# Projections and gate work of an attention chunk in another order

## The edit

The order within a chunk is changed, and no operation is added or removed. Projections run as f, k, then q, v in place of q, k, v, f. Exp and Ln of f, the two matmuls over spf and the four Exp activations of the decays are now emitted before the projections of q and v; the three SiLU activations come after. The dcrow matmuls stand behind q and v on TensorE, the transposes of K behind those and behind the SiLUs, and the copy of K transposed is the last VectorE instruction of the part, with a mark of its own, ktb. All of this is one function now, emitted ahead of chainB of the chunk before, which stood between emit_A2a and emit_A2b.

```diff
-                    for j in range(4):
-                        for dc in range(8):
-                            i = t.matmul(out=ps_q[:, j * 128:(j + 1) * 128],
-                                         lhsT=wq_b[:, dc * 512 + j * 128:dc * 512 + (j + 1) * 128],
-                                         rhs=xnTs(dc), start=(dc == 0), stop=(dc == 7))
-                    S.inc(i, "pe")
-                    for dst_ps, wsb in ((ps_k, wk_b), (ps_v, wv_b), (ps_f, wf_b)):
+                    for dst_ps, wsb in ((ps_f, wf_b), (ps_k, wk_b)):
                         for dc in range(8):
...
                         S.inc(i, "pe")
-                mk_proj_hist[gi] = S.val("pe")
-                slot_proj[pp] = mk_proj_hist[gi]
-                mk_proj = mk_proj_hist[gi]
+                mk_fk = S.val("pe")
 
                 @block.scalar
-                def _(sc, mk_proj=mk_proj, sl2=sl2):
-                    S.wait(sc, "pe", mk_proj)
+                def _(sc, mk_fk=mk_fk):
+                    S.wait(sc, "pe", mk_fk - 1)
                     i = sc.activation(out=etmp[:], in_=ps_f[:], func=AF.Exp, scale=-1.0)
                     S.guard(sc, i, "sc")
                     i = sc.activation(out=spf[:], in_=etmp[:], func=AF.Ln, bias=1.0)
-                    S.guard(sc, i, "sc")
-                    sc.activation(out=QTb[:, sl2:sl2 + 512], in_=ps_q[:], func=AF.Silu)
-                    sc.activation(out=Kb[:], in_=ps_k[:], func=AF.Silu)
-                    i = sc.activation(out=Vb[:, sl2:sl2 + 512], in_=ps_v[:], func=AF.Silu)
                     S.inc(i, "sc")
...
                 @block.tensor
-                def _(t, mk_silu=mk_silu,
-                      mk_chg=M.get(c - 1, {}).get("atm0", 0)):
-                    S.wait(t, "sc", mk_silu)
-                    S.wait(t, "dv", mk_chg)
-                    for j in range(4):
-                        i = t.matmul(out=ps_m1[:, j * 128:(j + 1) * 128],
-                                     lhsT=Kb[:, j * 128:(j + 1) * 128], rhs=identb[:],
-                                     start=True, stop=True)
-                    S.inc(i, "pe")
+                def _(t, mk_spf=mk_spf, mk_pst=M.get(c - 1, {}).get("st", 0)):
+                    S.wait(t, "sc", mk_spf)
+                    S.wait(t, "dv", mk_pst)
                     t.matmul(out=ps_g[:], lhsT=utones[:], rhs=spf[:],
                              start=True, stop=True)
                     i = t.matmul(out=ps_m2[0:1, 0:512], lhsT=ones_col[:], rhs=spf[:],
                                  start=True, stop=True)
                     S.inc(i, "pe")
...
                     i = sc.activation(out=etmp[:], in_=spf[:], func=AF.Exp, scale=-0.125)
                     S.inc(i, "sc")
                 M[c]["dd"] = S.val("sc")
...
+                @block.tensor
+                def _(t, pp=pp, xnTs=xnTs):
+                    for j in range(4):
+                        for dc in range(8):
+                            i = t.matmul(out=ps_q[:, j * 128:(j + 1) * 128],
+                                         lhsT=wq_b[:, dc * 512 + j * 128:dc * 512 + (j + 1) * 128],
+                                         rhs=xnTs(dc), start=(dc == 0), stop=(dc == 7))
+                    S.inc(i, "pe")
+                    for dc in range(8):
+                        i = t.matmul(out=ps_v[:], lhsT=xnTs(dc),
+                                     rhs=wv_b[:, dc * 512:(dc + 1) * 512],
+                                     start=(dc == 0), stop=(dc == 7))
+                    S.inc(i, "pe")
...
                     S.inc(i, "pe")
                 mk_dc = S.val("pe")
 
+                @block.scalar
+                def _(sc, mk_proj=mk_proj, sl2=sl2):
+                    S.wait(sc, "pe", mk_proj)
+                    sc.activation(out=QTb[:, sl2:sl2 + 512], in_=ps_q[:], func=AF.Silu)
+                    sc.activation(out=Kb[:], in_=ps_k[:], func=AF.Silu)
+                    i = sc.activation(out=Vb[:, sl2:sl2 + 512], in_=ps_v[:], func=AF.Silu)
+                    S.inc(i, "sc")
...
-                    v.tensor_copy(out=KTb[:, sl2:sl2 + 512], in_=ps_m1[:])
                     v.tensor_copy(out=dccol[:], in_=ps_m2[:, 0:4])
...
                 M[c]["st"] = S.val("dv")
+
+                @block.tensor
+                def _(t, mk_silu=mk_silu,
+                      mk_chg=M.get(c - 1, {}).get("atm0", 0)):
+                    S.wait(t, "sc", mk_silu)
+                    S.wait(t, "dv", mk_chg)
+                    for j in range(4):
+                        i = t.matmul(out=ps_m1[:, j * 128:(j + 1) * 128],
+                                     lhsT=Kb[:, j * 128:(j + 1) * 128], rhs=identb[:],
+                                     start=True, stop=True)
+                    S.inc(i, "pe")
+                mk_ktm = S.val("pe")
+
+                @block.vector
+                def _(v, mk_ktm=mk_ktm, sl2=sl2):
+                    S.wait(v, "pe", mk_ktm)
+                    i = v.tensor_copy(out=KTb[:, sl2:sl2 + 512], in_=ps_m1[:])
+                    S.inc(i, "dv")
+                M[c]["ktb"] = S.val("dv")
...
                 if c >= 1:
-                    chainA(c - 1, 0)
+                    chainA(c - 1, 0, M[c - 1]["ktb"])
                 emit_A2a(c)
                 if c >= 1:
                     chainB(c - 1, 0)
-                emit_A2b(c)
-                emit_A2c(c)
...
                 if c >= 1:
-                    stc = M[c]["st"]
+                    stc = M[c]["ktb"]
                     chainC(c - 1, 0, stc)
                     chainD(c - 1, 0, stc)
```

More of the change, by code:

```diff
@@ L486, in _ @@
                     i = sc.activation(out=spf[:], in_=etmp[:], func=AF.Ln, bias=1.0)
-                    S.guard(sc, i, "sc")
-                    sc.activation(out=QTb[:, sl2:sl2 + 512], in_=ps_q[:], func=AF.Silu)
-                    sc.activation(out=Kb[:], in_=ps_k[:], func=AF.Silu)
-                    i = sc.activation(out=Vb[:, sl2:sl2 + 512], in_=ps_v[:], func=AF.Silu)
                     S.inc(i, "sc")
[L492 to L496, removed]
+                mk_spf = S.val("sc")
                 @block.tensor
-                def _(t, mk_silu=mk_silu,
-                      mk_chg=M.get(c - 1, {}).get("atm0", 0)):
-                    S.wait(t, "sc", mk_silu)
-                    S.wait(t, "dv", mk_chg)
-                    for j in range(4):
-                        i = t.matmul(out=ps_m1[:, j * 128:(j + 1) * 128],
-                                     lhsT=Kb[:, j * 128:(j + 1) * 128], rhs=identb[:],
-                                     start=True, stop=True)
-                    S.inc(i, "pe")
+                def _(t, mk_spf=mk_spf, mk_pst=M.get(c - 1, {}).get("st", 0)):
+                    S.wait(t, "sc", mk_spf)
+                    S.wait(t, "dv", mk_pst)
                     t.matmul(out=ps_g[:], lhsT=utones[:], rhs=spf[:],
@@ L512, in _ @@
                     S.inc(i, "pe")
-                mk_kt = S.val("pe")
+                mk_ktg = S.val("pe")
                 @block.scalar
-                def _(sc, mk_kt=mk_kt, sl2=sl2):
-                    S.wait(sc, "pe", mk_kt)
+                def _(sc, mk_ktg=mk_ktg, sl2=sl2):
+                    S.wait(sc, "pe", mk_ktg)
                     sc.activation(out=Df[:, sl2:sl2 + 512], in_=ps_g[:], func=AF.Exp,
@@ L526, in emit_A2b @@
                 M[c]["dd"] = S.val("sc")
-            def emit_A2c(c):
-                sl2 = (c % 2) * 512
                 mk_dd = M[c]["dd"]
+                @block.tensor
[11 more added lines that the diff above has]
+                    S.inc(i, "pe")
+                mk_proj_hist[gi] = S.val("pe")
+                slot_proj[pp] = mk_proj_hist[gi]
+                mk_proj = mk_proj_hist[gi]
                 @block.tensor
@@ L543, in emit_A2c @@
                 mk_dc = S.val("pe")
+                @block.scalar
[5 more added lines that the diff above has]
+                    S.inc(i, "sc")
+                M[c]["silu"] = S.val("sc")
+                mk_silu = M[c]["silu"]
                 @block.vector
@@ L844, in build_nc @@
                 cl = nch - 1
-                stc = M[cl]["st"]
-                chainA(cl, 0)
+                stc = M[cl]["ktb"]
+                chainA(cl, 0, M[cl]["ktb"])
                 chainB(cl, 0)
```

## The program it belongs to

```python
xn = _layernorm(x)
x = x + attn(xn) + ffn(xn)
...
# attn: 4 heads of 256
q = silu(xn @ Wq.T); k = silu(xn @ Wk.T); v = silu(xn @ Wv.T)
f = log_sigmoid(xn @ Wf.T) / 8.0
s = 1.0 - exp(f)
def step1(S, inp):
    qt, kt, st, gt = inp          # gt = exp(f)
    S = S * gt[..., None, :] + kt[..., :, None] * st[..., None, :]
    return S, einsum('bhk,bhkm->bhm', qt, S)
_, ok = scan(step1, S0k, (q, k, s, gk))
qv = softmax(ok, axis=-1)
def step2(S, inp):
    qt, st, vt, gt = inp
    S = S * gt[..., :, None] + st[..., :, None] * vt[..., None, :]
    return S, einsum('bhm,bhmv->bhv', qt, S)
_, ov = scan(step2, S0v, (qv, s, v, gk))
o = silu(ov)
return (o * rsqrt(mean(o * o) + eps)) @ Wo.T
# ffn: silu(gate) * up and down, weights ternary, activations 8 bit
```

## Baseline

| | |
|---|---|
| median of 3 executions | 6849.23 us (6848.53 to 6878.75) |
| profiled execution, its own time | 6846.69 us |
| span of its slowest core | 6845.1 us |
| busy: TensorE matmul, VectorE, ScalarE | 2504.6, 2155.8, 1436.3 us |
| busy share: the same | 37%, 31%, 21% |
| chain that ended last: PE, DMA, DVE, ACT, issue | 30%, 24%, 22%, 14%, 9% |
| projections of the scan: first and last matmul of q starts | 1060.6, 4064.1 us |

### One profiled run, no edit

The page is one execution under the profiler, slowest core; times in us unless marked ns, Lnnn a source line. Parts: engine busy times, 40 slices in busy tenths (PEclk is TensorE's granted clock), DMA queues, the critical chain, the costliest instruction groups (busy, mean ns, idle before and its releaser), DMA issues.

```text
span 6845.1 us, 37653 instructions; the slowest of 8 cores (6823.0 to 6845.1 us)
## 1 busy us (share of the span) xinstructions
PE 2504.6 (37%) x10934; PEld 1232.0 (18%) x10934; DVE 2155.8 (31%) x4980; ACT 1436.3 (21%) x2000; POOL 334.6 (5%) x583
## 2 busy tenths in 40 slices
PE   0000003444444433434444442544355435443554
PEld 0000002222222221222222221211111111111111
DVE  3222123334334333443443433221322132213222
ACT  0000002433333332333333331200120012001200
POOL 0000110000000000000000000010001000100010
PEclk9999997665566655656656656765685568657855
DMA  4443232000000002000000002122222222222121
GB/s 157 162 159 113 86 93 44 14 19 19 15 19 18 15 10 67 19 14 19 19 14 19 19 4 83 55 66 66 65 65 62 65 62 65 64 62 68 59 76 53
DMA packets 201144, 371.55 MB, mean 54 GB/s; under 512 B 127216, under 2 KB 135408, under 8 KB 193776
## 3 DMA queue, kind: packets, MB, share of 16 engines
q0 software_dynamic: 80880, 331.39, 15.2%
q1 hardware_dynamic: 120064, 37.76, 2.6%
HBM read 314.58 MB, written 41.94 MB: 52 GB/s over the span
## 4 chain that ended last, share of the span: by engine, by line
PE 30%; DMA 24%; DVE 22%; ACT 14%; issue 9%; DVEq 1%; POOLq 0%; ACTq 0%; SPq 0%; POOL 0%
DMA wdslab<-wdq_s 5%; PE pd L1091 4%; PE pd L1281 4%; DMA wtmp<-wdT 3%; PE ps_q L467 3%; PE pd L1097 3%; DMA wslab<-wgq_s 2%; ACT L697 2%; DMA wslab<-wuq_s 2%; PE ps_k L473 2%; DMA wtmp<-wuT 2%; DMA wtmp<-wgT 2%; PE ps_m L536 2%; PE ps_f L473 2%; PE ps_v L473 2%
## 5 line engine op out<-in xcount | busy, mean ns | idle before, releaser
L1091 PE MATMUL pd<-xqTg,wslab 128*128 128x512 bf16 x1024 | 358.4, 513 | 772.5 <-DVE guT L1127 289.4
L1281 PE MATMUL pd<-wdslab,gcvt 128*128 128x512 bf16 x1024 | 446.0, 588 | 352.8 <-DMA wdslab<-wdq_s 227.1
L467 PE MATMUL ps_q<-xnT,wq_b 128*128 128x128 bf16 x2048 | 225.3, 307 | 915.3 <-DVE s2b L618 514.8
L418 ACT ACT_TABLE_LOAD x64 | 82.1, 1283 | 1630.2 <-DVE lncol L411 1630.2
L467 PEld LDWEIGHTS ps_q<-xnT,wq_b 128*128 128x128 bf16 x2048 | 211.9, 144 | 930.3 <-issue 930.3
L1127 DVE TENSOR_TENSOR guT<-pd,sgT 128x512 f32<-128x512 f32 x128 | 88.6, 692 | 839.6 <-ACT sgT L1109 839.6
L1109 ACT ACT_TABLE_LOAD x128 | 164.2, 1283 | 890.7 <-PE pd L1097 890.7
L784 ACT ACT_TABLE_LOAD x128 | 164.2, 1283 | 861.8 <-DVE eok L776 861.8
L1091 PEld LDWEIGHTS pd<-xqTg,wslab 128*128 128x128 bf16 x1024 | 114.2, 120 | 992.4 <-issue 953.3
L1398 ACT ACT_TABLE_LOAD x16 | 20.5, 1283 | 1248.4 <-DVE rrow L1389 1248.4
L1097 PE MATMUL pd<-xqTg,wslab 128*128 128x512 bf16 x1024 | 281.2, 424 | 0.0
(11 more groups left out here) (194 smaller groups left out, 5085.6 us busy)
## 6 DMA issues: line engine op xcount, KB each, us to landing
wdslab<-wdq_s POOLq DMA_DIRECT2D x256, 256.0 KB, 2.9
wtmp<-wgT POOLq DMA_DIRECT2D x16, 2048.0 KB, 8.4
wtmp<-wuT POOLq DMA_DIRECT2D x16, 2048.0 KB, 8.2
wtmp<-wdT POOLq DMA_DIRECT2D x64, 512.0 KB, 3.5
xin<-x POOLq DMA_DIRECT2D x64, 512.0 KB, 4.9
wslab<-wgq_s POOLq DMA_DIRECT2D x32, 1024.0 KB, 6.0
wslab<-wuq_s POOLq DMA_DIRECT2D x32, 1024.0 KB, 6.0
wgq_s<-wqb POOLq DMA_DIRECT2D x8, 1024.0 KB, 4.2
```

The source lines that it names most:

```text
L467: i = t.matmul(out=ps_q[:, j * 128:(j + 1) * 128], lhsT=wq_b[:, dc * 512 + j * 128:dc * 512 + (j + 1) * 128], rhs=xnTs(dc), start=(dc == 0 ...
L1091: i = t.matmul(out=pd[0][:, 0:512], lhsT=wslab[:, gbase + dc * 512 + isl * 128: gbase + dc * 512 + (isl + 1) * 128], rhs=xqTg[:, dc * GTOK ...
L1281: i = t.matmul(out=pd[sg * 2 + bi2][:, half * 512:(half + 1) * 512], lhsT=gcvt[:, ppd * 256 + bi2 * 128: ppd * 256 + (bi2 + 1) * 128], rhs ...
```

## Timing with the edit

Change in run time: -5.9%.

The changed kernel takes 6455.28 us (median of 8 runs, 6446.45 to 6469.58) against 6852.14 us before (8 runs taken with them): a ratio of 0.9412, 95% interval 0.9394 to 0.9431, 397 us less.

A forecast was written before the change was run, and what follows sets the result against it. It took each chunk's attention chain, hopping between engines with little overlap, as the bound: 21.1 us in place of 25.0, 3.8 us less, 64 times, about 240 us, giving 6615 us, range 6510 to 6740.

The forecast's parts named there:

- 3.8 us less per chunk: Attention stage, first projection to the transposes of qtb: 21.1 us in place of 25.0, 64 times, about 240 us.
- the starting distance: One chunk's time from its first projection (2309.72) to the first transposes of qtb (2334.72): 25.0 us before the change.
- ScalarE would start some 3.4 us after the chunk's start: Forget branch: f takes 3.4 us, Exp and Ln 2.7, cumulative matmuls 1.3, decay activations with their load 3.6, reaching 11.0.
- the first projection runs at the low clock wherever it stands: Start of the chunk: f, now first, takes twice its present spacing of 1.7 us, about 3.4 us, at low clock 0.52.
- q and v would end at about 12 us: Projections of q and v run under the decay activations; q costs 3.3 us at the low clock, less at the high.
- upper case: If the q projection runs at the high clock, about 5 us saved per chunk.
- the dcrow matmuls and the ones-row matmul would still take 2.6 us: Beside the SiLUs (2.9 us): dcrow matmuls 2.6 and stb 1.7, so stb at about 16.5, copy of K transposed 17.2.
- low-clock price: The 2.6 us forecast for the dcrow matmuls, beside the SiLUs and ahead of stb.
- the exposed softmax costs 3.8 us on the chain: First head's softmax no longer hides under the projections' activations: 3.8 us added, priced from the second head.
- moving f hides nothing: Slower side: SiLU and K transpose still end last; up to 2.8 us more per chunk, about 7030 us; slower: chance 0.06.

## Afterwards

### Why the gain was larger than forecast

The main cause of the 397 us is overlap. Before, the four projections ended before any activation of a chunk's f, q, k and v began, and TensorE stood idle while ScalarE worked; now Exp, Ln and the decays (the four Exp activations behind the gate matmuls) run under the k, q and v projections. The time from a chunk's first projection to the transposes of qtb fell from 25.3 to 19.1 us in the mean, and all else in a chunk kept its 21.4 us. With the f projection put first, and Exp and Ln waiting for it alone, the old kernel took 6698.7 us against 6848.4, 150 us less. Undoing in the changed kernel only the place of q and v, so that the decays wait for them again, took 178 us back, to 6633.5 us. Between these two kernels lie another 65 us (with these three the sum is 393 us, since the old kernel took 3.7 us less in these runs than in those that gave the 397), the net of three moves that were not tried apart: the decays now come before the SiLUs, so that the dcrow matmuls and stb run beside the SiLUs, the transposes of K come last, and the first head's softmax is exposed.

The forecast had 3.8 us less per chunk and the runs 6.2. Of the missing 2.4 us, 1.2 lie in where q and v end, 0.8 in what comes between them and the copy of K transposed, 0.3 in the starting distance, and 0.1 in rounding (25.0 less 21.1 is 3.9). These shares are worked out from rows of the trace after and the means over its chunks; no kernel was run that changes one of them alone. Point by point:

- That ScalarE would start some 3.4 us after the chunk's start, have spf at 6.1 us, the decays ready at 11.0 us: right. The trace after has spf at 6.3 us, the decays at 10.9 us.
- That the first projection runs at the low clock wherever it stands: right, granted clock 0.50 for the f projection and 3.4 us for its eight matmuls. The Trainium skill, "TensorE: Matmul & The Clock Gate", section "What's actually happening", has an idle array at 1.2 GHz; the trace agrees, 8.3 us of idle time come before it.
- That q and v would end at about 12 us, and that the SiLUs and the dcrow matmuls would start from there: this is the step that failed most, by 1.2 us. They ended at 10.7 us, before the decays at 10.9, so both branches started from the decays. The forecast priced q at 3.3 us, as the old order had it, where q ran first at a granted clock of 0.52; in the new order q's 32 matmuls took 1.8 us at 1.00. The forecast gave this as its upper case, about 5 us saved, and did not make it the likely one, though the trace before gave the ground: behind its first projection the granted clock was 1.00 (2313.00 to 2318.20, the other three projections).
- That the dcrow matmuls and the ones-row matmul would still take 2.6 us and, with stb behind them at 16.5 us, decide when the copy of K transposed ends, 17.2 us: this failed too, by 0.8 us. The two took 1.5 us at a granted clock of 1.00, and stb was ready at 13.8 us. But the copy did not wait for stb. It waited for the SiLUs, which ended at 13.7 us, and for the transposes of K behind them, and ended at 15.2 us in the mean, 4.4 us after the decays where the forecast had 5.2 from its 12 us. The low-clock price, wrong as it was, explains at most 0.3 us of this. A kernel with q and v moved ahead of the gate matmuls has both cases in one trace: in the 20 chunks in which the dcrow matmuls ran slow the copy ended 4.7 us after the decays, in the 21 in which they ran fast 4.5 us. The rest is that the forecast made this branch longer (4.5 us from its start to stb) than it was even in those slow chunks (4.1 us).
- That the exposed softmax costs 3.8 us on the chain: right. From okf to the end of qtb it takes 3.8 us (2291.80 to 2295.62), and the transposes wait for it. Put back under the projections it let the kernel run in 6342.8 us, 112 us less: 1.7 us per chunk, since its 2.0 us on ScalarE then delay the decays.
- The starting distance was read from one chunk, 25.0 us, and the mean is 25.3: the chunks before run from 24.4 to 26.2 us. That is 20 us in all.
- That moving f hides nothing, so that the kernel gets slower: refuted by the 150 us that f first brought by itself.

What the clock is worth depends on the order. In the old one, where the dcrow matmuls are on the path, extra matmuls put into TensorE's idle time brought them from 1.83 to 1.02 us and the kernel to 6775.1 us, 73 us less. In the new one they run beside the SiLUs, and by the two groups of chunks above their clock is worth about 0.2 us per chunk, some 10 us in all. These 10 us are read from rows and were not tried apart.

### What to carry to other kernels

Where two engines hand work back and forth, start with the branch that has the longest chain behind it, and lay the work that nothing waits for yet under the other engine's turn. Price a matmul that moves for both clocks: q took 3.3 us as the first projection and 1.8 us behind others. Then ask whether the branch is still the one that ends last: the dcrow matmuls went from 2.6 to 1.5 us, and in the new order that was worth about 0.2 us per chunk. A serial branch that the new order leaves bare is seen by who releases the last wait; moving it back was worth another 112 us here.

### What the runs showed of the hardware

- The function table of ScalarE is loaded again for Exp after Exp. In the trace before, the softmax's Exp is followed by a table load and the decays' Exp in all 62 chunks that have the first head's softmax there, and the new order has one between Ln and the decays' Exp in all 64. The Trainium skill, "ScalarE activation tables: per-element evaluation and per-set limits", section "Table sets in the compiler and the runtime", says that the loads are placed per block; the trace agrees, each separately emitted ScalarE part begins with one. So the new order saved none: ScalarE's busy time is 1436 us in both.
- Such a load costs 1.28 us and no more here: in the trace before spf's Ln ends at 2321.04, the load starts at 2321.11 and the next ACTIVATE at 2322.41. The Trainium skill, "ScalarE: Activation LUTs", section "What ACT_TABLE_LOAD costs", adds a drain of about 1380 ns to each switch; no such time shows in these rows.
- The clock made the old order uneven. Its chunks differ by up to 1.8 us in the distance, and by nearly as much (8.4 to 9.9 us) already at the end of the four projections: its k projection took 1.89 us in a chunk where the granted clock was 1.00 and 3.11 us in one where it was 0.58. Those of the changed kernel differ mostly by 0.3 us.
- The same idle time did not always leave the same clock. In the kernel with q and v ahead of the gate matmuls, TensorE stood idle for 3.78 us before the dcrow matmuls, and they and the ones-row matmul took 2.47 us at a granted clock of 0.50 in some chunks and 1.36 us at 0.97 in others. In the old order, after 3.8 to 4.2 us of idle time, they took 2.46 to 2.48 us in all 62 chunks.
